# A two-layer graph network on TensorE: self loops as constant slots, and the epilogues' elementwise work on ScalarE and VectorE in place of GpSimd

## What was changed

The five added self loops of a block become its last five slots: constant keys and zero attributes are written once, and 123 edges are gathered in place of 128. The sums then hold the self loops, and the row reduction writes them straight into one of two buffers `u`. GpSimd's part of the epilogue is gone. ScalarE scales x by the degree (`scale_x`) one block ahead of the turn and casts the high and the middle part of z from PSUM and from `u`; VectorE subtracts for the rest and the low part and forms `base` with one fused operation per row. The turn stands at another block, the reductions stand two sets earlier in VectorE's order, and after the last set TensorE applies W1 of epilogue 7 behind the first part of the second layer. The message matmuls write other columns of the same two banks.

```diff
 def turn_block(i):
-    return -(-EPILOGUES[i][1] * G // SET) + 2
+    return last_set_block(EPILOGUES[i][1] - 1) + 4
+
+
+def last_set_block(g):
+    return (g * G + G - 1) // SET
...
         z3 = sb("z3", [Q, G, PW], BF16)
-        s_sum = sb("s_sum", [Q, EP, XC], FP32)
-        u = sb("u", [Q, EP, 2 * C], FP32)
-        t1, zr = u[:, :, 0:C], u[:, :, C:2 * C]
+        u = [sb(f"u{s}", [Q, EP, 2 * C + 1], FP32) for s in range(2)]
         vt = sb("vt", [KB, EP * Q], BF16)
-        turn = sb("turn", [128, EP * PW], FP32)
-        u_last = ohr[1][0:Q, :, :, :].rearrange("p a b c -> p (a b c)").bitcast(FP32)
-        t1_last, zr_last = u_last[:, 2 * C:3 * C], u_last[:, 3 * C:4 * C]
+        turn = sb("turn", [128, EP * Q], FP32)
         turn_last = ohl[1][:, :, :, :].rearrange("p a b c -> p (a b c)").bitcast(FP32)
         def flat(i):
...
         used = [0]
         pset = [pb(f"pset{s}", [128, 2, 512], FP32) for s in range(2)]
         acc = [pb(f"acc{s}", [128, 512], FP32) for s in range(2)]
         epb = pb("epb", [128, 2, 512], FP32)
+
+        def z_cols(n):
+
+            return epb[0:Q, 0, 0:n * 2 * C].rearrange("p (m c) -> p m c", c=2 * C)
         def bank2(g):
...
             gp.iota(iota2[:, :, :], [[1, SLOTS], [0, 2]], base=0, channel_multiplier=0,
                     allow_small_or_imprecise_dtypes=True).then_inc(consts, 1)
             gp.memset(keys[:, :, WINDOWS:WINDOWS + 1], 0.0).then_inc(consts, 1)
+            gp.memset(attrs[:, :, SLOTS - LOOPS:SLOTS], 0.0).then_inc(loops_ready, 1)
+            gp.iota(pairs[:, :, 2 * (SLOTS - LOOPS):2 * SLOTS].rearrange("p j (e t) -> p j e t", t=2),
+                    [[Q * WD, J], [1, WD], [0, 2]], base=0, channel_multiplier=WD).then_inc(loops_ready, 1)
             gp.memset(x3[:, :, C:XC], 1.0).then_inc(consts, 1)
             gp.memset(x3[:, :, XC + C:2 * XC], 0.0).then_inc(consts, 1)
             gp.memset(x3[:, :, 2 * XC + C:3 * XC], 0.0).then_inc(consts, 1)
             def gather_edges(j):
                 gp.wait_ge(off_ready, j + 1)
-                gp.indirect_dma_start(pairs[:, j, :], None, edges,
+                gp.indirect_dma_start(pairs[:, j, 0:2 * (SLOTS - LOOPS)], None, edges,
                                       bass.IndirectOffsetOnAxis(off_idx[:, j:j + 1], 0)).then_inc(pairs_in[j], 16)
             def gather_attrs(j):
-                gp.indirect_dma_start(attrs[:, j, :], None, edge_attr,
+                gp.indirect_dma_start(attrs[:, j, 0:SLOTS - LOOPS], None, edge_attr,
                                       bass.IndirectOffsetOnAxis(off_idx[:, j:j + 1], 0)).then_inc(attrs_in[j], 16)
             gather_edges(0)
...
-            split_sums(0)
-            for s in xnat_in:
-                gp.wait_ge(s, 16)
-            for i, (a, b) in enumerate(EPILOGUES[:-1]):
-                n = b - a
-                wide = [Q, n, C]
-                deg_n = deg[:, a:b].unsqueeze(2)
-
-                gp.wait_ge(acc_read, b)
-                if i >= 1:
-                    gp.wait_ge(t_ready, i)
-                    gp.wait_ge(z3_ready, i)
-                    gp.wait_ge(base_ready, i)
-                gp.tensor_scalar(deg[:, a:b], s_sum[:, 0:n, C], 1.0, None, ALU.add).then_inc(deg_done, 1)
-                gp.tensor_tensor(u[:, 0:n, 0:C], s_sum[:, 0:n, 0:C], x_nat[:, a:b, :], ALU.add).then_inc(sums_read, 1)
-                gp.wait_ge(deg_done, i + 1)
-                gp.tensor_copy(stats[:, a:b, 0:3], deg_n.broadcast_to([Q, n, 3]))
-                gp.tensor_tensor(u[:, 0:n, C:2 * C], x_nat[:, a:b, :], deg_n.broadcast_to(wide), ALU.mult).then_inc(u_ready, 1)
-
-                z = zs(i)
-                c = 5 * i
-                gp.wait_ge(zs_ready, i + 1)
-                gp.tensor_copy(z3[:, a:b, 0:C], z[:, :, 0:C]).then_inc(pch, 1)
-                gp.tensor_tensor(t1[:, 0:n, :], z[:, :, C:2 * C], deg_n.broadcast_to(wide), ALU.mult).then_inc(pch, 1)
-                gp.wait_ge(pch, c + 1)
-                gp.tensor_tensor(zr[:, 0:n, :], z[:, :, 0:C], z3[:, a:b, 0:C], ALU.subtract).then_inc(pch, 1)
-                gp.wait_ge(pch, c + 2)
-                gp.tensor_tensor(t1[:, 0:n, :], t1[:, 0:n, :], z[:, :, 0:C], ALU.add).then_inc(pch, 1)
-                gp.wait_ge(pch, c + 3)
-                gp.tensor_copy(z3[:, a:b, C:2 * C], zr[:, 0:n, :]).then_inc(pch, 1)
-                gp.wait_ge(pch, c + 5)
-                gp.tensor_tensor(z3[:, a:b, 2 * C:3 * C], zr[:, 0:n, :], z3[:, a:b, C:2 * C], ALU.subtract).then_inc(z3_ready, 1)
-                gp.wait_ge(pch, c + 4)
-                gp.tensor_tensor(base[:, a:b, :], t1[:, 0:n, :], z[:, :, 2 * C:3 * C], ALU.add).then_inc(base_ready, 1)
-                if i in (0, 1, 3, 4):
-                    split_sums((0, 1, 3, 4).index(i) + 1)
+            for j in range(J):
+                split_sums(j)
...
                 link(ins)
             def reduce_sums(g):
+                i, m = divmod(g, EP)
                 dve.wait_ge(acc_done, g + 1)
-                if g >= EP and g % EP == 0:
-                    dve.wait_ge(sums_read, g // EP)
-                dve.tensor_reduce(s_sum[:, g % EP, :], acc[g % 2][0:Q, 0:XW].rearrange("p (t c) -> p c t", t=3), AX.X, ALU.add)\
+                if i >= 2 and m == 0:
+                    dve.wait_ge(t_ready, i - 1)
+                dve.tensor_reduce(u[i % 2][:, m, C:2 * C + 1], acc[g % 2][0:Q, 0:XW].rearrange("p (t c) -> p c t", t=3), AX.X, ALU.add)\
                    .then_inc(acc_read, 1)
+
+            def z_rest(i):
+
+                a, b = EPILOGUES[i]
+                n = b - a
+                dve.wait_ge(hi_ready, i + 1)
+                dve.tensor_tensor(u[i % 2][:, 0:n, 0:C], z_cols(n)[:, :, 0:C], z3[:, a:b, 0:C], ALU.subtract)
+                for m in range(n):
+                    ins = dve.scalar_tensor_tensor(out=base[:, a + m, :], in0=z_cols(n)[:, m, C:2 * C],
+                                                   scalar=stats[:, a + m, 0:1], in1=base[:, a + m, :],
+                                                   op0=ALU.mult, op1=ALU.add)
+                ins.then_inc(rest_ready, 1)
+
+            def z_low(i):
+
+                a, b = EPILOGUES[i]
+                dve.wait_ge(mid_ready, i + 1)
+                dve.tensor_tensor(z3[:, a:b, 2 * C:3 * C], u[i % 2][:, 0:b - a, 0:C], z3[:, a:b, C:2 * C], ALU.subtract)\
+                   .then_inc(z3_ready, 1)
...
                 for g in range(G):
-                    if k == last_set(g) + 8:
+                    if k == last_set_block(g) + 6:
                         reduce_sums(g)
-            for g in range(G):
-                if last_set(g) + 8 >= NSETS:
-                    reduce_sums(g)
+                for i in range(len(EPILOGUES)):
+                    if k == turn_block(i) + 9:
+                        z_rest(i)
+                    if k == turn_block(i) + 14:
+                        z_low(i)
             last = len(EPILOGUES) - 1
-            a = G - 1
-            deg_1 = deg[:, a:G].broadcast_to([Q, C])
-            dve.wait_ge(acc_read, G)
-            dve.tensor_scalar(deg[:, a:G], s_sum[:, 0, C:XC], 1.0, None, ALU.add).then_inc(lchain, 1)
-            dve.tensor_tensor(u_last[:, 0:C], s_sum[:, 0, 0:C], x_nat[:, a, :], ALU.add)
-            dve.wait_ge(lchain, 1)
-            dve.tensor_copy(stats[:, a, 0:3], deg[:, a:G].broadcast_to([Q, 3]))
-            dve.tensor_tensor(u_last[:, C:2 * C], x_nat[:, a, :], deg_1, ALU.mult).then_inc(u_last_ready, 1)
-
-            z = zs(last)[:, 0, :]
-            dve.wait_ge(zs_ready, last + 1)
-            dve.tensor_copy(z3[:, a, 0:C], z[:, 0:C]).then_inc(lchain, 1)
-            dve.tensor_tensor(t1_last, z[:, C:2 * C], deg_1, ALU.mult).then_inc(lchain, 1)
-            dve.wait_ge(lchain, 2)
-            dve.tensor_tensor(zr_last, z[:, 0:C], z3[:, a, 0:C], ALU.subtract).then_inc(lchain, 1)
-            dve.wait_ge(lchain, 3)
-            dve.tensor_tensor(t1_last, t1_last, z[:, 0:C], ALU.add).then_inc(lchain, 1)
-            dve.wait_ge(lchain, 4)
-            dve.tensor_copy(z3[:, a, C:2 * C], zr_last).then_inc(lchain, 1)
-            dve.wait_ge(lchain, 6)
-            dve.tensor_tensor(z3[:, a, 2 * C:3 * C], zr_last, z3[:, a, C:2 * C], ALU.subtract).then_inc(z3_last_ready, 1)
-            dve.tensor_tensor(base[:, a, :], t1_last, z[:, 2 * C:3 * C], ALU.add).then_inc(lchain, 1)
-
-
-            dve.wait_ge(deg_done, last)
-            dve.tensor_reduce(deg_sum[:, :], deg[:, :], AX.X, ALU.add).then_inc(deg_ready, 1)
+            reduce_sums(G - 2)
+            z_low(last - 2)
+            reduce_sums(G - 1)
+            z_rest(last - 1)
+            z_low(last - 1)
+            z_rest(last)
+            z_low(last)
+            dve.tensor_reduce(deg_sum[:, :], stats[:, :, 0], AX.X, ALU.add).then_inc(deg_ready, 1)
...
                     w += n
                 ins.then_inc(evac, 1)
+            def scale_x(i):
+                a, b = EPILOGUES[i]
+                for s in xnat_in:
+                    act.wait_ge(s, 16)
```

(92 more changed lines are left out.)

## The computation

```python
def _mp_layer(x, src, dst, edge_attr, W, b):
    n = x.shape[0]
    loops = jnp.arange(n, dtype=src.dtype)
    src2 = jnp.concatenate([src, loops])
    dst2 = jnp.concatenate([dst, loops])
    ea2 = jnp.concatenate([edge_attr, jnp.zeros((n, edge_attr.shape[1]), dtype=edge_attr.dtype)], axis=0)
    x_i = x[dst2]
    x_j = x[src2]
    msg = jnp.concatenate([x_i, x_j, ea2], axis=1) @ W + b      # W1: 129x128, W2: 257x64
    agg = jax.ops.segment_sum(msg, dst2, num_segments=n)
    return jax.nn.relu(agg)
...
h = jax.nn.relu(_mp_layer(x, src, dst, edge_attr, W1, b1))
out = _mp_layer(h, src, dst, edge_attr, W2, b2)
result = _layernorm(x + jax.nn.log_softmax(out, axis=1), axis=-1)
```

## Where the time went without the edit

| what | value |
|---|---|
| time, median of 3 | 251.22 us |
| profiled execution | 249.95 us, its span 248.1 us |
| PE / PEld busy | 190.8 / 170.9 us |
| DVE busy | 182.8 us |
| ACT busy | 111.7 us |
| POOL busy | 97.4 us |
| mean granted TensorE clock | 0.95 |
| chain that ended last | PE 45%, DVE 35%, POOL 8%, DMA 5%, ACT 2% |

### Its profile

The page is one execution under the profiler, slowest core; times in us unless marked ns, Lnnn a source line. Parts: engine busy times, 40 slices in busy tenths (PEclk is TensorE's granted clock), DMA queues, the critical chain, the costliest instruction groups (busy, mean ns, idle before and its releaser), DMA issues.

```text
span 248.1 us, 5170 instructions
## 1 busy us (share of the span) xinstructions
PE 190.8 (77%) x2044; PEld 170.9 (69%) x2044; DVE 182.8 (74%) x478; ACT 111.7 (45%) x181; POOL 97.4 (39%) x147
## 2 busy tenths in 40 slices
PE   0344697669759959849698978949989999999930
PEld 0133696649747948828686866937969999999930
DVE  2978999947985988975996895894210494899881
ACT  2427276627645737726655855845621010111110
POOL 6688730234742971640941891860615000000000
PEclk9999999979998999997979999997999999999985
DMA  1342100000000000000000000000000001011000
GB/s 46 104 123 59 12 3 0 3 0 3 0 3 3 0 3 1 3 1 0 3 0 3 0 3 0 3 0 4 0 3 0 3 0 34 1 34 25 15 15 21
DMA packets 8907, 3.30 MB, mean 13 GB/s; under 512 B 8091, under 2 KB 8406, under 8 KB 8881
## 3 DMA queue, kind: packets, MB, share of 16 engines
q1 hardware_dynamic: 7841, 1.98, 3.8%
q0 software_dynamic: 1040, 0.97, 1.6%
HBM read 2.13 MB, written 0.81 MB: 12 GB/s over the span
## 4 chain that ended last, share of the span: by engine, by line
PE 45%; DVE 35%; POOL 8%; DMA 5%; ACT 2%; issue 2%; DVEq 0%; POOLq 0%
PE pset L991 14%; DVE ohr L563 13%; DVE ohl L563 12%; PE acc L991 7%; PE acc L943 7%; PE pset L929 7%; PE epb L973 3%; POOL u L421 2%; POOL u L424 2%; POOL deg L420 2%; DMA x_nat<-in_x_tiles 2%; PE epb L982 2%; DVE adj L553 2%; PE epb L961 2%; DVE s_sum L576 2%
## 5 line engine op out<-in xcount | busy, mean ns | idle before, releaser
L816 ACT ACTIVATE adj<-pset 125x1000 bf16<-125x1000 f32 (+7 forms) x100 | 81.2, 839 | 23.0 <-PE pset L929 19.5
L943 PE MATMUL acc<-x,adj 125*125 125x195 bf16 x625 | 73.3, 259 | 9.7 <-DVE s_sum L576 9.7
L563 DVE TENSOR_TENSOR ohl<-iota,keys 128x1000 bf16<-128x1000 bf16 (+1 forms) x79 | 57.8, 732 | 27.9 <-PE pset L929 26.5
L943 PEld LDWEIGHTS acc<-x,adj 125*125 125x125 bf16 x625 | 60.2, 144 | 12.3 <-issue 5.9
L929 PE MATMUL pset<-ohr,ohl 128*125 128x125 bf16 x625 | 56.8, 238 | 8.8 <-DVE ohr L563 8.4
L929 PEld LDWEIGHTS pset<-ohr,ohl 128*125 128x125 bf16 x625 | 49.7, 151 | 13.4 <-issue 7.8
L563 DVE TENSOR_TENSOR ohr<-iota,keys 128x1000 bf16<-128x1000 bf16 (+1 forms) x79 | 58.7, 743 | 0.0
L991 PE MATMUL pset<-z,adj 125*125 125x192 bf16 x425 | 36.7, 246 | 0.0
L991 PEld LDWEIGHTS pset<-z,adj 125*125 125x125 bf16 x425 | 35.4, 136 | 0.3 <-issue 0.2
L429 POOL CAST z<-turn 125x192 bf16<-125x192 f32 x8 | 5.3, 664 | 56.1 <-ACT turn L840 56.1
L991 PE MATMUL acc<-z,adj 125*125 125x192 bf16 x200 | 17.6, 247 | 0.0
(11 more groups left out here) (139 smaller groups left out, 222.3 us busy)
## 6 DMA issues: line engine op xcount, KB each, us to landing
x_nat<-in_x_tiles SPq DMA_DIRECT2D x1, 406.2 KB
x_nat<-in_x_tiles SPq DMA_DIRECT2D x1, 375.0 KB
out<-x SPq DMA_DIRECT2D x2, 187.5 KB
out<-x SPq DMA_DIRECT2D x3, 93.8 KB
adj<-in_dst SPq DMA_DIRECT2D x1, 208.5 KB
out<-x SPq DMA_DIRECT2D x1, 125.0 KB
adj<-in_edges,adj POOLq DMA_INDIRECT x5, 4.3
adj<-in_edge_attr,adj POOLq DMA_INDIRECT x5, 3.4
```

Source lines behind the costliest of these rows:

```text
L563: ins = dve.tensor_tensor(out=oh[k % 3][:, 0:n, :, :], in0=iota2[:, 0:Q, :].unsqueeze(1).broadcast_to([128, n, Q, 2]), in1=key[:, k * SET: ...
L816: ins = act.activation(adj4[0:Q, g, :, i * WD:(i + n) * WD].rearrange("p h (w e) -> p h w e", e=WD), rows[:, w - k * SET:w - k * SET + n, ...
L943: ins = pe.matmul(acc[g % 2][0:Q, 0:XW], adj4[0:Q, g, h, :], x3[:, h, :], start=(h == 0), stop=(h == G - 1))
```

## Measured

The changed kernel took 218.06 us (median of 4 runs, 217.69 to 218.17), the kernel before 252.47 us beside it (4 runs, 250.89 to 256.75). Ratios are taken from fast executions alone, which leaves out the 256.75 us here and four of the eight runs of the kernel before that stand beside the last two experiments. The profiled execution took 218.17 us, its span is 216.4 us.

What follows compares the result with a forecast made beforehand. TensorE and VectorE were taken to set the pace together, their waits being one loss. Epilogues of 17 us in place of 19.5 save 2.6 each, 18 for seven: 251.2 - 18 = 233; predicted 232.5 us, range 223 to 243.

Steps and rivals of the forecast that it cites:

- the stretching of VectorE's work by GpSimd: In each epilogue: one-hot comparisons took 1.04 us beside GpSimd's arithmetic against 0.67; such stretching was estimated at about 2 us.
- Added work: On VectorE per epilogue: one subtraction, three fused operations and a last subtraction add about 1.3 us.
- gain about 1.5 us an epilogue: On ScalarE: 11.5 to 12.3 us of work in 19 gains about 1.5, so it isn't the limit.
- the rival: ScalarE's scaling and casts stand between evacuations, TensorE waits, each epilogue costs 0.5 us more: 255 us; no separate chance.
- The step that failed: While the blocks run: an epilogue takes 17 us in place of 19.5, saving 2.6 us for each of seven.
- TensorE's own work: TensorE's need per epilogue after the change, put at about 15 us.
- VectorE's need: VectorE's work per epilogue after the change, put at about 15.5 us.
- The coupling by shallow buffers: Between TensorE and VectorE: with it, an epilogue was expected to take 17 us, against VectorE's need of about 15.5.
- The forecast of 18 us for the stage: Over seven epilogues: 2.6 us saved in each, 18 us in all, taken from 251.2 us.
- the two waits that would go: TensorE's 16.8 us before turning the sums and 8.0 us before window rows with unread banks should nearly go.
- The start and the tail: The start gains two tiny operations on idle GpSimd; the tail keeps its length within 0.5 us.

Runs made afterwards that it cites:

- the last two experiments: The kernel before with only reductions two sets earlier (233.03 us, ratio 0.9249), and with only turns one block and key turns two sets later (246.88 us, 0.9745).

## Looking back

### Why the prediction was wrong

The prediction was 232.5 us, with 223 to 243 as its range; 218.06 us were measured.

**Cause of the measured outcome.** TensorE works in order, and it stopped at every full epilogue but the last: 16.8 us before seven turns (a turn is its transposition of the sums and the scaled x), for GpSimd's four-operation chain on sums that VectorE reduced late, and 8.0 us before rows whose bank waited for such a reduction. Behind four of the seven stops its clock fell to the lower level, and VectorE stood 26.5 us without free buffers. The change takes these stops away: the stage between the first and the eighth turn went from 129.0 to 99.7 us. That this is the main part was shown by giving the kernel before only the new places of the reductions and the turns, with GpSimd still doing its work: 230.6 us against 255.1, ratio 0.902, where the whole change gives 0.865. That is 0.098 of 0.135; with both times set against the 251.2 us of the kernel before that stood beside the changed one, it is 20.7 of 33.2 us, so about two thirds. Only the reductions two sets earlier gave 0.925. The rest is VectorE's time beside GpSimd's arithmetic: putting that arithmetic back costs 10.3 to 10.8 us.

**Two ways to the same gain.** The changed kernel with the old places and with a copy of GpSimd's arithmetic running beside it, whose results nobody waits for, gave 0.913: TensorE's stops before turns were 3.7 us in place of 16.8. Doing both (the changed kernel with its new places and with that copy running) gave 0.896. So the one removes 0.098 and the other 0.087 of the old time, and the second adds 0.007 (0.902 to 0.896) to 0.018 (0.913 to 0.896). They don't add up, since both take away the same wait.

**Contention.** The prediction put the stretching of VectorE's work by GpSimd at 2 us an epilogue. The running copy made VectorE's busy time 98.5 us in six intervals, against 86.6 in the changed kernel: 2.0 us each, as predicted. In the kernel before it was more: 95.0 us in six intervals with 1.36 us an epilogue less to do, so 95.0 + 8.2 - 86.6 = 16.6, 2.8 each. The copy costs 10.3 us at the old places (233.25 against 222.91 us in the same rounds, 0.040 of the old time) and 10.8 us at the new ones (228.84 against 218.06; 0.030 by the ratios). It costs that because VectorE is the limit once the stops are gone: with the copy it is busy 98.5 of 100.2 us.

**Added work.** The prediction gave VectorE 1.3 us an epilogue for the subtraction, three fused operations and the low part. The trace of the changed kernel shows 0.35 + 0.66 + 0.35 = 1.36. Right.

**ScalarE.** It was said to gain about 1.5 us an epilogue and not to be the limit. It gained 0.75 (70.6 to 75.2 us in six intervals), and it isn't the limit: busy 83.2 of 99.7 us in the stage, with 0.7 us of TensorE's weight loads waiting for its scaling. So the rival, that TensorE would wait for ScalarE and each epilogue take 0.5 us more, did not come.

**The step that failed: 17 us for an epilogue in place of 19.5.** It was built from 15.5 us of VectorE's work, 15 of TensorE's and 1.5 for the coupling. Six full intervals measured 89.1 us, 14.85 each, down from 115.7, 19.3 each. All three terms were too large:
- TensorE's own work, "about 15". It was 86.4 / 6 = 14.4 after. The 15.0 and 15.5 were read from two stretches of 19 us of the kernel before in which the clock was 1.00; these held 167 and 179 products, where an interval has 1010 / 6 = 168, so for 168 products they give 15.1 and 14.5. Over all six intervals it had been 94.2 / 6 = 15.7, at a clock of 0.94. So the clock gives back part of the time as well, up to 9.0 of the 129.0 us, and the prediction had no word of it.
- VectorE's need, "about 15.5". It was 95.0 / 6 = 15.8 before and 86.6 / 6 = 14.4 after. With 1.36 added and 2.0 of stretching gone, 15.2 would remain. The other 0.8 us is the stretching itself, which was 2.8 us in the kernel before: the comparisons took 770 and 753 ns there in these intervals and take 669 now, and fifteen operations on the edge attributes took 388 and take 284.
- The coupling by shallow buffers, put at 1.5 us an epilogue (17 against 15.5). It was 0.45: 14.85 against 14.4. The 1.5 had no row behind it.

VectorE's need and the coupling together are 17 - 14.85 = 2.15 us an epilogue. The forecast of 18 us for the stage became 29.3, and the time 218 in place of 232.5. Two slips are small: 19.5 - 17 is 2.5 and not 2.6, which makes 17.5 for seven, and nothing was given for the step from 233 to 232.5. The direction, and the two waits that would go, were right. The start and the tail gained 1.2 us each; the tail was said to keep its length within 0.5.

**What stays open.** The self loops as slots were not tried by themselves; no experiment kept them outside with the rest of the change. The weight of the old places in the changed kernel (0.873 against 0.865, 222.9 against 218.1 us) is known only roughly, 0.0075 to 0.02, as the two weren't timed together. Why GpSimd's own work stretched VectorE's by 2.8 us an epilogue and its copy by 2.0 isn't shown. The later turn alone gave 0.9745 with an interval of 0.949 to 1.0002, too wide for a size.

### What to carry to other kernels

When an in-order engine waits for a result of another engine, count in sets how far the producer's instructions stand behind in its own queue before moving the work elsewhere: here a reduction two sets earlier (ratio 0.925) gave more than half of what a rewrite of the whole epilogue gave (0.865). Two waits that hide behind one another are one loss, and two cures of it don't add. When stops of TensorE go, its products also return to the higher clock (0.93 to 1.00 here), so its old busy time is too long as a floor (94.2 us for six intervals, 86.4 after).

### What the runs showed that was not expected

**GpSimd hardly moves beside back-to-back comparisons.** In the changed kernel a subtraction of five columns on GpSimd took 3.98 us beside VectorE's comparisons and 0.24 a little later, when VectorE ran something else, while the comparisons stayed at 0.67. Each of the two long operations ended next to an instruction of VectorE that wasn't a comparison, a reduction at 79.99 and the scalar operations from 83.79 on. Timeline of the changed kernel (start us, duration us, what):

```profile
76.14 3.98 POOL L379 TENSOR_TENSOR se_rest<-se,stats 125x5 f32<-125x5 f32 x1
...
77.36 0.67 DVE L528 TENSOR_TENSOR ohl<-iota,keys 128x1000 bf16<-128x1000 bf16 x1
...
79.99 0.35 DVE L542 TENSOR_REDUCE u<-acc 125x65 f32<-125x195 f32 x1
80.19 3.75 POOL L381 CAST stats<-se_rest 125x15 bf16<-125x15 f32 x1
...
83.79 0.28 DVE L495 TENSOR_SCALAR adj<-adj,thr 125x128 f32<-125x128 int32 x1
...
84.02 0.24 POOL L383 TENSOR_TENSOR se_rest<-se_rest,stats 125x5 f32<-125x5 f32 x1
```

GpSimd's spans are rough, but 3.98 against 0.24 is beyond that. With the larger operations of the kernel before, both sides paid: a comparison took 1.04 us beside them and 0.67 without, and a product of 125x192 on GpSimd took 0.93 us beside VectorE and 0.51 at 187.5 us, when VectorE was idle. The Trainium skill (SBUF — State Buffer, section "Who interferes with whom") says that a VectorE instruction with two SBUF inputs contends with a GpSimd instruction that reads SBUF, that the shared ports are an exclusive lock, and that the order of issue decides who blocks; the trace agrees that each side can delay the other, by 3.98 and 1.04 us, though no run here shows the lock itself.

**The same places are worth 0.098 or at most 0.02.** In the kernel before the new places gave 0.098 of its time; in the changed kernel the old ones cost 0.0075 by the ratios and 4.9 us, 0.019, by the times. With them TensorE stops before turns 4.4 us for ScalarE's scaling, where it stopped 16.8 for GpSimd's four operations: what a place is worth hangs on the length of the chain that it hides.
